# A two-layer decoder kernel: the keys and values of both cross attentions are projected inside the first attention

## Chip, cores and metric

The kernel runs on one core of one Trainium2 chip. The metric is the device time of one execution in microseconds (us). Before the change three runs took 1527.25, 1531.51 and 1533.62 us, median 1531.51.

## What is computed

Two decoder layers over `x` (2 batches, 512 tokens, 256 features) with a context `ctx` of 2 x 1024 tokens. Cut to what matters:

```python
x = x + attn16(LN(x))                 # layer 0, self: scores (1+dot)^2 / (0.1 + 1 - dot) of unit q and k
x = x + cross16(LN(x), ctx)           # layer 0, cross: 16 heads of 16, keys and values from ctx
x = x + moe_top2(LN(x))
x = x + local16(LN(x))                # layer 1, self: rope, a window of 128
x = x + cross8(LN(x), ctx)            # layer 1, cross: 8 heads of 64, keys and values from ctx
x = x + moe_hash(LN(x))
# cross16: k = ctx @ Wk + bk, v = ctx @ Wv + bv     cross8: k = ctx @ Wk, v = ctx @ Wv
```

The context is the same for both cross attentions and does not depend on `x`.

## The kernel before, in words

Every sublayer is a chain of stages, and a stage is one block in which each engine runs its own list; the next stage begins when all engines are through and SP has seen the DMAs that it waits for. The tiles of a stage carry its tag: `ya` is the first attention, `xa` the second (cross, 16 heads), `f` the first experts, `wa` the third attention (local), `c` the last (cross, 8 heads), `g` the last experts. `x` and the transposed context `ctxT` stay on chip; `xnT` holds the transposed normalised tokens and is free once a sublayer has projected them. A matrix product in single precision is done on a high and a low part, three matmuls for each block of 128 input features (`matmul3`, L93), so a projected block is six matmuls; the split is a ScalarE copy and a subtraction.

**Norm** (`stage_norm`, L198). SP loads the weights, VectorE and ScalarE normalise, split the weights (L265, L287) and then evacuate the transposed tokens (L269, L290). ScalarE waits for the first three weights (`to_split`) ahead of its first split, and the tokens' copies come behind.

**Projection** (`stage_project`, L308; attentions of 16 heads). For `ya` and `wa` the tokens' queries and keys are projected, and in `ya` normalised in 16 products on VectorE (L449), then transposed; for `xa` queries and keys are projected straight into 512-column chunks, four of queries and eight of keys. Each chunk is cut into three 16-bit parts by ScalarE, VectorE and POOL in turn (L404/L406, L472, L399, L492), and SP stores them to DRAM (L504); the values stay on chip. At its end SP waits for all stores (L507). `load_stacks` (L510) brings the parts back as stacks of 96 rows, for four heads at a time (a group), in three DMAs for queries and three for keys: three, two and one parts. A query part is broadcast with a leading step of zero. The first group's are issued by ScalarE at the projection's end, the rest by SP.

**Attention** (`stage_attend`, L523). There are eight groups of four heads (batch by batch). In `ya` a unit is two key tiles of one head against all queries, 1024 columns; 64 units. TensorE makes the scores (L699), ScalarE takes a logarithm and an exponential (L762, L765), VectorE adds (L832, the weights), and TensorE multiplies with the values six units later (L726) into one of two accumulators. VectorE ends a group with a copy, a shuffle and three steps of division (L841 to L856). TensorE may run three units ahead of the weights and ScalarE three (`probs_ready`). SP loads groups 1 to 3, then 4 to 7 as their slots come free, then blanks the expert slots in DRAM (`blank_slots`, L1320: two large writes and two of many 16-byte pieces). In `xa` and `wa` score maxima are taken ahead on VectorE (L817, L809), transposed to rows, and stored by SP into the stacks as two more rows (L602); the group's scores wait for that. POOL divides there (L635 to L638). `stage_out` (L879) multiplies with the output weights and adds to `x`: all eight tiles in `ya`, the second batch's four in `xa` and `wa`, where the first four are done among the units.

**The last attention** (`stage_wide`, L953). Eight pairs of heads, eight units each, 64 in all. An order is written out by hand (`side_tasks`): beside a unit's scores (L1100, L1101) and the values' product two units later (L1114) TensorE does the tasks of pairs to come:

```python
out += [("max", p + 1, k) for k in range(16 * i // 5, 16 * (i + 1) // 5) if i < 5]
if i == 6: out.append(("rows", p + 1, 0))
out += [("v", p // 2 + 1, 2 * (p % 2) + k) for k, at in enumerate((5, 7)) if i == at]
out += [(kind, p + 2, c) for kind, c, at in (("q", 0, 4), ("k", 0, 5), ("k", 1, 6)) if i == at]
```

Each task goes through one of three PSUM buffers, which TensorE takes in turn and VectorE frees in the same order: a query or key task is six matmuls, a value task twelve half as wide, all 16 maxima of a pair are reduced on VectorE (L1206), and `rows` transposes them (L1076), for which they must be combined (L1222). VectorE divides the pair before at unit 4, behind that unit's tasks (L1236 to L1238). POOL adds the weights up for the sums (L1043), ScalarE has the exponential (L1172) and two copies of each query and key block (L1154, L1160). Before the first scores stand the tasks of pair 0 (maxima, rows, four value tasks) and the projections of pair 1.

## Time and profile before

| | us |
|---|---|
| median of three runs | 1531.51 |
| the profiled execution | 1535.16 |
| its span, first to last instruction | 1533.4 |
| first attention `ya`: norm and projection / scores / output | to 81.5 / to 243 / to 257 |
| second `xa`: norm / projection / scores / output | to 270 / to 306.6 / to 557 / to 574 |
| third `wa`: scores begin / output ends | 870.5 / 996 |
| last `c`: norm / up to the first scores / scores / output | to 1010.8 / 1048.6 / 1283 / 1308 |

TensorE is busy for 1181.8 us of the span (77%), VectorE for 941.1 (61%), ScalarE for 719.9 (47%), POOL for 448.1 (29%). These are means over stages with different limits, so a stage has to be read by itself: which engine is busy there, at what granted TensorE clock (1.00 is 2.4 GHz, 0.50 is 1.2 GHz), and, where none is, what the next instruction waited for.

### The profile page before, as it was taken

The page shows a single profiled execution, that of the slowest core. Times are in us where ns is not written, and L with a number is a line of the kernel's source. Part 1 is how long each engine was busy: PE and PEld are TensorE (multiplying, and loading weights), DVE is VectorE, ACT ScalarE, POOL GpSimd, SP SyncE. Part 2 cuts the span into 40 slices and gives each one's busy share as a digit, 9 for nine tenths or more (in the row PEclk, how much of TensorE's full clock was granted, in tenths as well). Part 3 has the DMA queues.
Part 4 walks back from the last instruction along what each step waited for, and adds up shares of the span by engine and source line. Part 5 has one row for each costly group of instructions (what it writes and reads, how often), then busy time and mean ns, then how long its engine had stood idle before and what let it go on. Part 6 is the DMA issues. An engine that isn't in the chain of part 4 may idle for free. (4 is left out here: it accounts for less than half of the span.)

```text
span 1533.4 us, 21396 instructions
## 1 busy us (share of the span) xinstructions
PE 1181.8 (77%) x7228; PEld 767.0 (50%) x7228; DVE 941.1 (61%) x1751; ACT 719.9 (47%) x990; POOL 448.1 (29%) x386
## 2 busy tenths in 40 slices
PE   5456666769999968888856379659999997279995
PEld 4300004612223228788855257536555553179995
DVE  6647775468787715466648457267777582546664
ACT  3289992406665644344412225263555342444551
POOL 2310000361111123502253404423555464440014
PEclk9667777959999997999987679879999998689998
DMA  4331701441130003433231421010000000453324
GB/s 126 97 89 43 175 0 34 155 93 31 32 62 2 1 1 93 142 82 110 83 121 41 133 69 49 1 56 0 1 1 1 1 1 0 130 166 101 111 84 145
DMA packets 94145, 102.21 MB, mean 67 GB/s; under 512 B 15449, under 2 KB 83946, under 8 KB 93274
## 3 DMA queue, kind: packets, MB, share of 16 engines
q1 hardware_dynamic: 85195, 81.93, 19.1%
q0 software_dynamic: 4752, 13.09, 2.4%
q10 hardware_dynamic: 4095, 5.82, 1.4%
q8 instruction: 64, 1.05, 0.3%
q14 instruction: 39, 0.32, 0.1%
HBM read 72.47 MB, written 28.21 MB: 66 GB/s over the span
## 5 line engine op out<-in xcount | busy, mean ns | idle before, releaser
L817 DVE TENSOR_REDUCE xaa_mx<-xaa_side 128x1 f32<-128x512 f32 x256 | 157.7, 681 | 38.5 <-PE xaa_side L677 37.5
L755 ACT ACTIVATE xaa_probs<-xaa_sc 128x1024 f32<-128x1024 f32 x128 | 127.5, 1023 | 110.2 <-PE xaa_sc L699 109.8
L1043 POOL TENSOR_TENSOR c_total<-c_total,c_probs 128x1024 f32<-128x1024 f32 x48 | 117.2, 2443 | 73.5 <-ACT c_probs L1172 72.2
L832 DVE SCALAR_TENSOR_TENSOR yaa_probs<-yaa_sc,yaa_lnb 128x1024 f32<-128x1024 f32 x64 | 78.0, 1223 | 61.1 <-ACT yaa_lnb L765 61.1
L677 PE MATMUL xaa_side<-xa_kst,xa_qst 96*128 96x512 bf16 x256 | 102.7, 418 | 11.8 <-PEq L344 6.1
L1172 ACT ACTIVATE c_probs<-c_sc 128x1024 f32<-128x1024 f32 x64 | 65.6, 1024 | 94.5 <-PE c_sc L1101 94.1
L699 PE MATMUL yaa_sc<-ya_qst,ya_kst 96*128 96x512 bf16 x128 | 53.1, 511 | 66.8 <-DVE yaa_probs L832 48.5
L699 PE MATMUL xaa_sc<-xa_qst,xa_kst 98*128 98x512 bf16 x256 | 91.6, 387 | 15.2 <-issue 13.0
L1206 DVE TENSOR_REDUCE c_mx<-c_side 128x1 f32<-128x512 f32 x128 | 83.6, 686 | 21.8 <-PE c_side L1069 21.7
L677 PEld LDWEIGHTS xaa_side<-xa_kst,xa_qst 96*128 96x128 bf16 x256 | 25.3, 99 | 98.8 <-DVE xaa_mx L817 81.7
L765 ACT ACTIVATE yaa_lnb<-yaa_lnb,yat_peak 128x1024 f32<-128x1024 f32 x64 | 73.5, 1148 | 2.1
L699 PEld LDWEIGHTS yaa_sc<-ya_qst,ya_kst 96*128 96x128 bf16 x128 | 8.3, 106 | 130.6 <-DVE yaa_probs L832 95.0
L762 ACT ACTIVATE yaa_lnb<-yaa_sc,yat_one 128x1024 f32<-128x1024 f32 x64 | 70.1, 1096 | 0.0
L1114 PE MATMUL c_acc<-c_probs,c_v 128*64 128x512 f32 x256 | 68.6, 616 | 0.2
L726 PE MATMUL xaa_acc<-xaa_probs,xa_vaug 128*32 128x512 f32 x512 | 68.0, 604 | 0.4 <-ACT xaa_probs L755 0.4
L1917 POOL TENSOR_TENSOR f_cell_l<-f_raw,f_cell_h 128x768 fp32r<-128x768 f32 x18 | 33.1, 1842 | 117.9 <-ACT f_cell_h L2096 117.8
L635 POOL TENSOR_TENSOR xaa_den<-xaa_den,xaa_rec 128x512 f32<-128x512 f32 x8 | 10.2, 1277 | 194.3 <-ACT xaa_rec L772 194.3
L1961 PE MATMUL f_up<-f_cell_h,f_xs_h 128*128 x184 | 55.3, 300 | 10.5 <-POOL f_cell_l L1917 10.5
L1069 PE MATMUL c_side<-c_k,c_q 128*128 128x512 f32 x128 | 54.7, 462 | 8.4 <-DVE c_k L1199 8.4
L2103 ACT ACTIVATE f_act_t<-f_up 128x256 f32<-128x256 f32 x64 | 24.0, 376 | 78.9 <-PE f_up L1963 78.9
L1651 ACT ACTIVATE g_h<-g_up 128x512 f32<-128x512 f32 x44 | 26.2, 595 | 69.9 <-PE g_up L1550 69.9
L1497 POOL DMA_INDIRECT g_back<-g_work,g_ids x22 | 21.2, 965 | 124.7 <-DVE g_work L1766 120.2
(568 smaller groups left out, 3655.0 us busy)
## 6 DMA issues: line engine op xcount, KB each, us to landing
g_raw<-in_L_ffn_W SPq DMA_DIRECT2D x64, 256.0 KB, 3.5
f_raw<-in_L_ffn_w_gate SPq DMA_DIRECT2D x32, 128.0 KB, 2.3
f_raw<-in_L_ffn_w_up SPq DMA_DIRECT2D x32, 128.0 KB, 2.4
f_raw<-in_L_ffn_w_down SPq DMA_DIRECT2D x32, 128.0 KB, 2.4
xa_k_parts<-xap_kc SPq DMA_DIRECT2D x4, 768.0 KB, 3.5
xn<-f_sorted ACTq DMA_DIRECT2D x23, 130.0 KB, 2.2
f_sorted<-blank SPq DMA_DIRECT2D x1, 2944.0 KB, 16.0
g_rows<-g_sorted POOLq DMA_DIRECT2D x22, 130.0 KB, 2.5
```

The source lines that it names most:

```text
L677: last = nc.tensor.matmul(ps[:, :], qst[0:ROWS, h, qt * P:(qt + 1) * P], kst[0:ROWS, h, half * 512:(half + 1) * 512], start=True, stop=True)
L699: last = nc.tensor.matmul(ps[:, half * 512:(half + 1) * 512], kst[0:rows, h, kt * P:(kt + 1) * P], qst[0:rows, h, :], start=True, stop=True)
L726: last = nc.tensor.matmul(out[VW * j:VW * (j + 1), :], m.vaug[:, b * kt_n + kt, 4 * g + j, :], probs[:, (4 * quad + j) % PR, i * 512:(i + ...
L755: nc.scalar.activation(probs[:, u % PR, 0:cols], sc[u % NS][:, 0:cols], ACT.Exp, scale=float(D) ** -0.5).then_inc(probs_ready, 1)
L762: nc.scalar.activation(lnb[:, u % 3, :], sc[u % NS][:, :], ACT.Ln, bias=R.yat_one[:, 0:1], scale=-1.0)\
L765: nc.scalar.activation(lnb[:, u % 3, :], lnb[:, u % 3, :], ACT.Exp, bias=R.yat_peak[:, 0:1], scale=-1.0).then_inc(rec_done, 1)
L817: ins = nc.vector.tensor_reduce(out=out[:, i // 2 % 4, i // 8, i % 2:i % 2 + 1], in_=ps[:, :], op=ALU.max, axis=AX.X)
L832: nc.vector.scalar_tensor_tensor(out=probs[:, u % PR, :], in0=sc[u % NS][:, :], scalar=3.0 + YAT_EPS, in1=lnb[:, u % 3, :], op0=ALU.add, o ...
L1043: nc.gpsimd.tensor_tensor(out, probs[:, (u - 1) % PR, :] if kt == 1 else out, probs[:, u % PR, :], ALU.add).then_inc(summed, 1)
L1114: last = nc.tensor.matmul(acc[D1 * j:D1 * (j + 1), :], v[:, p // 2 % 2, kt, at:at + D1], probs[:, u % PR, j * 512:(j + 1) * 512], start=kt ...
L1172: nc.scalar.activation(probs[:, u % PR, :], sc[u % 2][:, :], ACT.Exp, scale=float(D1) ** -0.5)\
L1206: last = nc.vector.tensor_reduce(out=mx[:, p % 2, i // 8, i // 2 % 4, i % 2:i % 2 + 1], in_=ps[:, :], op=ALU.max, axis=AX.X)
```

## The change

1. **Later weights.** In `ya`'s projection SP also loads the key and value weights of `c` and the key weight and bias of `xa`; once `ya`'s value matmuls are done, ScalarE and POOL split them, the two of `c` (2048 columns in all) into `xnT`, ahead of their chunk work.
2. **Projections among `ya`'s units.** Forty tasks, at units 2, 3, 5, 6, 8, ... up to 60: eight of `xa`'s keys (parts, evacuated in two VectorE steps, finished on POOL), sixteen of `c`'s keys and sixteen of its values (one copy each). SP stores them to DRAM. One accumulator of `ya` makes room for one side buffer. POOL takes over the division. The output matmuls of `ya`'s first four tiles become tasks at units 46, 49, 52 and 55, and `stage_out` does four tiles.
3. **Order on SP in `ya`.** Stacks of groups 1 to 3, then `blank_slots`, then the stores of the tasks with the later stack loads between them.
4. **`xa`** has no key weight and no key chunks; SP loads the key stacks of groups 0 to 3 at the start of the projection.
5. **Stacks.** The key parts lie in DRAM in the opposite order, so that queries need no broadcast, and both sides of a stack DMA have 48, 32 or 16 rows as their first dimension.
6. **`c`** splits one weight instead of three. SP loads keys and values of the first pairs ahead of that weight, and later ones as buffers come free. A key task is no work for TensorE any more: ScalarE and VectorE split it from SBUF. Value tasks are gone. The maxima are dealt over six units instead of five.

```diff
 # stage_project, yat
+                    act.wait_ge(later_in, 16 * (3 + KE))
+                    act.wait_ge(v_mm, n_v)
+                    nc.scalar.activation(R.xnT.hi[:, :, :], wide_full[:, :, :], ACT.Copy).then_inc(later_high, 1)
...
+                    pool.wait_ge(later_high, 1)
+                    nc.gpsimd.tensor_tensor(R.xnT.lo[:, :, :], wide_full[:, :, :], R.xnT.hi[:, :, :].bitcast(FP32),
+                                            ALU.subtract)
...
+                if cross:
+                    for gr in range(G):
+                        load_stacks(sp, m, gr, "k")
 # load_stacks
-        for n, part in ((3, 0), (2, 1), (1, 2)):
-            src = dram[0:n, :, 4 * g:4 * g + 4, :] if stack is m.kst else \
-                dram[part:part + 1, :, 4 * g:4 * g + 4, :].broadcast_to([n, D, 4, dram.shape[3]])
-            sp.dma_start(stack[at:at + D * n, 4 * g:4 * g + 4, :], src).then_inc(m.stack_in[g], 16)
+        for n, q_from, k_from in RUNS:
+            lo = k_from if stack is m.kst else q_from
+            sp.dma_start(stack[at:at + D * n, 4 * g:4 * g + 4, :],
+                         dram[lo:lo + n, :, 4 * g:4 * g + 4, :].rearrange("c d h t -> (c d) h t"))\
+                .then_inc(m.stack_in[g], 16)
 # stage_attend
+                first, last = G * UPG + 14, G * UPG + 14 + 3 * ST
+                return [task for n, task in enumerate(later_tasks) if u == 2 + 3 * n // 2] + [
+                    ("out", 0, t) for t in range(ST) if u == first + 3 * t]
...
+                if yat:
+                    blank_slots(sp, R)
+                    for u in range(units):
+                        if u >= UPG and u % UPG == 0 and u // UPG - 1 + G < GR:
+                            load(u // UPG - 1 + G)
+                        for task in side_tasks(u):
+                            put_away(sp, *task)
...
-                if yat:
-                    blank_slots(sp, R)
...
+                    if kind == "parts":
...
+                        if n >= 2:
+                            dve.wait_ge(parts_out[n % 2], 16 * (n // 2))
+                        nc.vector.tensor_scalar(high, ps[:, :], bias, None, ALU.add).then_inc(later_step, 1)
+                        dve.wait_ge(later_step, n + 1)
+                        nc.vector.scalar_tensor_tensor(out=rest, in0=ps[:, :], scalar=bias, in1=high, op0=ALU.add,
+                                                       op1=ALU.subtract).then_inc(side_done, 1)
+                        return
+                    if kind in ("keys", "values"):
+                        at = later_tasks.index((kind, gr, i)) - n_parts
+                        if at >= 4:
+                            dve.wait_ge(later_out[at % 4], 16 * (at // 4))
+                        nc.vector.tensor_copy(later[:, at % 4, :], ps[:, :]).then_inc(side_done, 1)
+                        return
...
                     if yat:
+                        for _ in side_tasks(u + 1):
+                            side(n)
+                            n += 1
                         weights(u)
-                        if u >= 2 and after(u - 2) is not None:
-                            sums_after(after(u - 2))
                         continue
 # stage_wide
-            out += [("max", p + 1, k) for k in range(16 * i // 5, 16 * (i + 1) // 5) if i < 5]
+            out += [("max", p + 1, k) for k in range(16 * i // 6, 16 * (i + 1) // 6) if i < 6]
...
+                            last = nc.vector.tensor_tensor(k1[other, slot, at], kraw[own, p % 2, at],
+                                                           k1[own, slot, at].bitcast(FP32), ALU.subtract)
 # attention_wide: SP's list at the start of the norm stage
+            def early(sp):
+                for i in range(2):
+                    load_keys(sp, R, kraw, k_in, i)
+                for i in range(2):
+                    load_values(sp, R, v, v_in, i)
```

## Rows read from the trace of the kernel before

**Rows 1.** Windows: stretch, us, busy PE PEld DVE ACT POOL, clock, DMA share, GB/s

```profile
75.00:80.00 5.00, 0.00 (x0) 0.00 (x0) 0.00 (x0) 0.00 (x0) 0.00 (x0) 0.50 0.17 65
180.00:200.00 20.00, 12.84 (x56) 1.72 (x48) 14.65 (x17) 19.68 (x20) 0.00 (x0) 0.76 0.12 9
860.00:870.00 10.00, 0.00 (x0) 0.00 (x0) 0.00 (x0) 0.00 (x0) 0.00 (x0) 0.50 0.44 130
1000.00:1005.00 5.00, 2.96 (x14) 2.79 (x15) 2.64 (x11) 3.85 (x8) 0.00 (x0) 0.51 0.78 272
1100.00:1120.00 20.00, 19.98 (x85) 10.55 (x85) 14.65 (x23) 10.10 (x13) 11.45 (x5) 1.00 0.00 1
```

**Rows 2.** Timeline, first attention, VectorE: start, us, instruction, idle and releaser

```profile
220.98 1.23 DVE L832 SCALAR_TENSOR_TENSOR yaa_probs<-yaa_sc,yaa_lnb 128x1024 f32<-128x1024 f32 x1 [0.96 <-ACT yaa_lnb L765]
```

**Rows 3.** Timeline, first attention: VectorE; SPq issues a DMA

```profile
50.15 7.97 DVE L449 TENSOR_TENSOR yap_qk<-yap_qk,yap_lns 128x256 f32<-128x256 f32 x16
...
81.46 2.02 SPq L518 DMA_DIRECT2D ya_qst<-ya_q_parts  x3
...
153.92 0.42 SPq L1325 DMA_DIRECT2D f_sorted<-blank  x1
...
163.80 7.33 SPq L1325 DMA_DIRECT2D g_sorted<-blank  x1
```

**Rows 4.** Page, costliest groups: POOL in the last attention (busy, mean ns)

```profile
L1043 POOL TENSOR_TENSOR c_total<-c_total,c_probs 128x1024 f32<-128x1024 f32 x48 | 117.2, 2443 | 73.5 <-ACT c_probs L1172 72.2
```

**Rows 5.** Timeline: one head pair of the last attention

```profile
1123.16 0.40 PE L1100 MATMUL c_sc<-c_q,c_k 128*128 128x512 f32 x1
...
1124.66 1.39 DVE L1199 TENSOR_TENSOR c_q<-c_side,c_q 64x512 fp32r<-64x512 f32 x2 [1.11 <-ACT c_q L1154]
...
1125.61 1.08 PE L1114 MATMUL c_acc<-c_probs,c_v 128*64 128x512 f32 x4
...
1126.62 0.50 PE L95 MATMUL c_side<-ctxT_h,c_wkh 128*128 128x512 f32 x1
...
1126.99 2.77 POOL L1043 TENSOR_TENSOR c_total<-c_total,c_probs 128x1024 f32<-128x1024 f32 x1 [3.46 <-ACT c_probs L1172]
...
1127.53 2.77 DVE L1238 SCALAR_TENSOR_TENSOR xn<-c_acc_s,c_total 128x512 f32<-128x512 f32 x1
...
1128.11 0.40 PE L1100 MATMUL c_sc<-c_q,c_k 128*128 128x512 f32 x1
```

**Rows 6.** DMA issues: KB each, median us from issue to landing

```profile
g_sorted<-blank SPq DMA_DIRECT2D x1, 2816.0 KB, 18.9
...
ya_q_parts<-yap_qc SPq DMA_DIRECT2D x4, 384.0 KB, 2.6
```

**Rows 7.** Timeline: the stages around the second attention

```profile
256.16 0.42 DVE L898 TENSOR_TENSOR x<-x,yao_y 128x256 f32<-128x256 f32 x1 [1.31 <-PE yao_y L890]
...
277.86 1.17 POOL L492 TENSOR_TENSOR xap_qc<-xap_rest,xap_qc 128x512 bf16<-128x512 f32 x1 [0.21 <-ACT xap_qc L399]
...
300.61 0.76 DVE L426 TENSOR_TENSOR xa_vaug<-xap_v,xa_bv 128x256 f32<-128x256 f32 x2 [0.68 <-PE xap_v L97]
...
306.59 1.94 SPq L518 DMA_DIRECT2D xa_qst<-xa_q_parts  x3
...
329.65 1.29 SPq L602 DMA_DIRECT2D xa_qst<-xaa_neg  x2
```

**Rows 8.** Tile of the second attention's scores: ns min/median/max, first and last start

```profile
L699 PE MATMUL xaa_sc<-xa_qst,xa_kst x256: 376/380/634, 341.2 to 552.3; 98*128 98x512 bf16 x128
```

**Rows 9.** Timeline: third attention's start, last one's norm

```profile
877.09 3.74 DVE L823 COPY waa_mxm<-waa_mx 128x16 f32<-128x16 f32 x1
...
883.67 0.27 PE L671 MATMUL waa_side<-window,ident_b 128*128 128x128 bf16 x1 [7.62 <-DMA wa_kst<-wa_k_parts]
...
996.41 0.40 SPq L228 DMA_DIRECT2D c_wq<-in_L_xattn_Wq  x1
...
1003.55 1.04 ACT L287 ACTIVATE c_wqh<-c_wq 128x1024 fp32r<-128x1024 f32 x1
```

More of the change, by code:

```diff
@@ L194, in setup_work, with stage_norm @@
     return before, behind
-def stage_norm(nc, R, tag, loads=(), padded=None, splits=(), ahead=(), setup=None):
+def stage_norm(nc, R, tag, loads=(), padded=None, splits=(), ahead=(), setup=None, whole=3):
     with stage(nc, R, tag) as s:
@@ L210, in stage_norm @@
         to_split = s.sem("to_split")
-        n_split = min(3, len(loads)) if splits else 0
+        n_split = min(whole, len(loads)) if splits else 0
         scale_ready, normed_odd = s.sem("scale_ready"), s.sem("normed_odd")
@@ L317, in stage_project @@
     keys = kt_n * P
-    chunks = [(b, w, k, c) for b in range(B) for w, n in (("q", 1), ("k", keys // 512)) for k in range(KE)
-              for c in range(n)]
+    chunks = [(b, w, k, 0) for b in range(B) for w in ("q" if cross else "qk") for k in range(KE)]
     n_tok = 0 if cross else 2 * NT
@@ L505, in _ @@
                                          comp[:, :, b, k, :]).then_inc(stored, 16)
-                for stored in q_stored + k_stored:
+                for stored in q_stored + ([] if cross else k_stored):
                     sp.wait_ge(stored, 16 * KE)
@@ L1118, in _ @@
                 for n in range(len(before)):
-                    side(n)
+                    side(order[n])
                 n = len(before)
@@ L1137, in _, with side @@
                 copies = [0]
-                def side(n):
-                    kind, p, i = order[n]
+                def side(task):
+                    kind, p, i = task
+                    n = number.get(task)
                     if kind == "den":
@@ L1153, in side @@
                             own, slot = halves(j)[0], p % RP * 2 + j
-                            last = nc.scalar.activation(first[own, slot, at], side_ps[n % 3][own, :], ACT.Copy)
+                            last = nc.scalar.activation(first[own, slot, at], full[own, :], ACT.Copy)
                         last.then_inc(high_done, 1)
@@ L1164, in _ @@
                 for n in range(len(before)):
-                    side(n)
+                    side(order[n])
                 n = len(before)
@@ L1240, in _ @@
                 for n in range(len(before)):
-                    side(n)
+                    side(order[n])
                 n = len(before)
@@ L1247, in _ @@
                     for _ in side_tasks(p, i):
-                        side(n)
+                        side(order[n])
                         n += 1
```

294 lines of the change are left out of this document (197 added, 97 removed).

## The prediction, made before any run of the change

> **What bounds the kernel now.** The stages run one after the other, so each has its own bound. First the windows by stage, for busy shares and the granted clock. In the eight head pairs of the last cross attention TensorE is busy for 19.98 of 20 us at clock 1.00: it is the bound. In the first attention it is busy for 12.84 of 20 at clock 0.76, while ScalarE is busy for 19.68. Where two stages meet no engine works at all and the DMA engines drain a thin tail, 65 GB/s at a share of 0.17 in one, 130 GB/s in another [rows 1]. Then the instructions in order of time: in the first attention VectorE takes 1.23 us for a unit of weights and has then waited 0.96 for ScalarE, so a unit takes 2.19 us, two ScalarE passes [rows 2]. Last the DMA queue's own order, which decides what a new transfer stands behind [rows 3].
>
> **The first attention, projection.** ScalarE and POOL now split 2048 columns of later weights between the value matmuls and the normalising products, which take 7.97 us on VectorE from 50.15 [rows 3]. POOL pays 2443 ns for 1024 columns [rows 4], so 4.9 us. A VectorE operation whose inputs all lie in SBUF took 2.77 us instead of 0.69 (half of the pair that took 1.39) while POOL's addition ran, and ended just behind it [rows 5]. By the order of ScalarE's and POOL's work I put POOL's start 0.9 us ahead of the products (an estimate), so they wait 4.0, and the two splits of 256 columns cost 1.2: **+5.2**, bounds 0 and 6.1. The Trainium skill (SBUF — State Buffer, "Who interferes with whom") says that a VectorE instruction with two SBUF inputs and a GpSimd instruction that reads SBUF shut each other out for the whole instruction; the trace agrees (2.77 against 0.69 us). By that rule the new key subtractions of the last attention, whose two inputs both come to lie in SBUF, wait too; without it this +5.2 is 0. Next the tail: 325 KB in 75 to 80 us at 65 GB/s. With the stacks spread, at the 272 GB/s of the weight loads [rows 1], that takes 1.2 us: **-4.5** with what runs past 80, bounds 0 and -5.5.
>
> **The first attention, scores.** The new order of the SP queue matters most. It issues 18 stack loads (three took 2.02 us, so 12 at most; I take 11) [rows 3], then the blanking of the slots, moved up from the end, and only then stores. Before, blanking ran from 153.92 to the landing 18.9 us behind 163.80, 28.8 us [rows 3, 6]. The store of the first projected block is queued behind it and lands about 41 us after the stage's start. VectorE's third such block (unit 5, done ahead of unit 4's weights) reuses the first one's buffer and waits for that store. Behind the waiting instruction stand the weights of units 4 and on; ScalarE may run ahead by three units and stops before unit 7, which it would have begun at about 1.3 + 7 x 2.19 = 16.6 us. After the wait come two evacuations, the weights of unit 4 and two score matmuls, about 3.8 us: 41 + 3.8 - 16.6 = **+28.2**. A store usually lands 2.6 us after its issue [rows 6]; even if it could overtake the transfers, SP itself is held for 17.2 us (153.92 to 163.80 + 7.33) issuing them, which leaves 11 + 17 + 3 + 3.8 - 16.6, 18 us. Bounds 18 and 34.
>
> The 40 projections are six matmuls each, 1.49 us at full clock (1126.62 to 1128.11) [rows 5], 60 us in all, beside the scores. In 20 us TensorE had 12.84 x 0.76 = 9.8 us of work at full clock; 6.1 tasks add 9.1: 18.9 of 20, which fits above a clock of 0.94. VectorE has 14.65, gains 6.1 x 0.69 and loses the divisions (three of 0.69 in 8 units): 16.5. It fits without slack. There is one side buffer: evacuation, scores, six matmuls and weights chain to 6.3 or 7.0 us for three units against 6.57. That is some 2 us over the stage; the eight blocks with two VectorE steps and the ten units around the output matmuls cost about 3 each: **+8**, bounds 0 and 26. The division goes to POOL: at the end four operations of 512 columns at about 1.2 us instead of three of 0.69, **+2.7**. The output stage does four tiles instead of eight, 0.42 + 1.31 each [rows 7]: **-6.9**. The four moved tiles' matmuls are in the +8. Together **+32.7**.
>
> **The second attention.** One weight less is split, **-1**. Eight of twelve chunks go, each 1.17 + 0.21 us apart on POOL, 11.0 us; the wait for the key store goes too: values end at 301.4, the next stage begins at 306.59 [rows 7], 4.4 beside the 0.8 that a stage change takes. Of these 15.4 I take **-14.5**, as the query stores now stand behind 3.1 MB of key loads (12 us at 272 GB/s, from 270); bounds -11 and -15.4. The maxima's rows were issued at 329.65 + 1.29, and the first scores came at 341.2 [rows 8]: 10 us for 8 KB, behind stack loads. At 2.6 us they come at 333.5: **-7.7**, bounds 0 and -8.
>
> **The third attention** gets only the spread. 1.3 MB of tail at 130 GB/s become 4.8 us at 272, -5.2. TensorE's wait of 7.62 for the second group shrinks less: a small copy on VectorE took 3.74 us there, to 880.8, and the second group's maxima stand behind it, so of the time to 883.67 [rows 9] I count -3.3. Rows behind the stack loads, as above but with less queued, -2.5: **-11**, bounds -5 and -14.
>
> **The last attention.** Its norm stage now first loads 3.1 MB of keys and values. The query weight, 0.5 MB, is behind them: 3.7 MB at 272 GB/s is 13.5 us, so about 1011 where ScalarE began to split at 1003.55 [rows 9] without waiting. Two splits of three fall away (2.4 us): **+5**, bounds -2 and +8. Before the first scores four value tasks of 1.49 go; two of them stood ahead of the rows: **-3**, bounds 0 and -6.
>
> In a pair TensorE loses two key and two value tasks, 5.95 us; with all six pairs that have them, 36. But the maxima are now dealt over six units, and the last three of them come after the division in VectorE's order. From a pair: queries end on TensorE at 1123.16. VectorE evacuates them from 1124.66 to 1126.05, divides, the third step held by POOL until 1130.30 [rows 5], then reduces three maxima (2.1) and combines them, again beside POOL's next addition: 1133.1. TensorE reaches the row transposes, which need that, after two pairs of scores (1.9), the value product (1.0) and three maxima (0.75) with one short wait, at 1127.3. It stands 5.8 us there, with 0.7 in smaller waits 6.5. So five pairs lose 0.6 each, the first (no division) gains 3, the seventh (no projections) loses 3: **+3**, bounds -33 (no wait) and +8.
>
> **Sum**: 32.7 - 23.2 - 11 + 5 = +3.5 on the profiled execution's 1535.2, that is 1538.7. It lies 3.7 above the median of the three runs, 1531.5; against that **1535**.
>
> **Rivals.** A measurement tells about 0.5%, 7.7 us, from no change, 1523.8 to 1539.2.
> *The forecast (0.52)*: moved work and new waits cancel; its own range is 1522 to 1548.
> *The blocked store (0.08)*: VectorE's wait costs nothing because the stores get through. For it: DMA share 0.12 later in the stage [rows 1]. Against: one queue, in order. 1535 - 28 = 1507.
> *The pairs keep their gain (0.17)*: the division is not held by POOL at its new place and the maxima follow at once. The stall is then 6.5 - 4.4 = 2.1, so 3.8 x 6 = 23 us come off instead of 3 on: 1509. For it: TensorE is the bound there today.
> *Slower: the projections do not fit beside the scores (0.15)*: in the first attention TensorE stays at the clock of today. It decides below 0.94. At 0.76 to 0.85 the 18.9 us become 22 to 25 of 20 over some 57 units, 14 to 30 us, 18 more than the 8 above: 1553.
> *The loads don't spread (0.08)*: the tails stay, and the 4.5, 7.7 and 11 are lost: 1558.
>
> **How the numbers follow.** Faster: the two gaining rivals but for 0.02, and 0.10 of the forecast: 0.33. No change: 0.26 of the forecast and 0.06 of the rivals' edges: 0.32. Slower: the rest, 0.35. The range 1510 to 1556 leaves out about half of each rival at its end, 0.18 in all.
>
> **What would show it.** Right: VectorE idle for 25 us or more once, some 12 us into the first attention's scores, released by a DMA of the stored parts; the normalising products about 13 us instead of 8; first scores of the second attention within 4 us of the rows' issue; a wait of the query weight's split on its DMA; in a pair, TensorE idle before the row transposes for 5 us with the maxima behind a long third division step. Wrong: no such idle time in the first attention, clock 0.8 or less there with ScalarE waiting on scores, or a pair of 25 us.

## The result, and the profile after

The changed kernel takes 1549.66 us (median of four runs, 1545.66 to 1553.45) against 1532.57 for the kernel before: a ratio of 1.0114, 95% interval 1.0091 to 1.0138. It is **slower by 1.1%**, a small change, though the interval leaves out 1. The range of the prediction (1510 to 1556) holds it, the number 1535 lies 14.7 us below it, and the forecast's own range (1522 to 1548) misses it by 1.7 us. So the sum is to be taken apart.

First and last scores of the four attentions cut both executions into stretches. In the views by tile the two times behind the count are the first and the last start. The kernel before (the second attention is in [rows 8]):

```profile
L699 PE MATMUL yaa_sc<-ya_qst,ya_kst x128: 376/596/634, 81.5 to 224.7; 96*128 96x512 bf16 x128
...
L695 PE MATMUL waa_sc<-wa_qst,wa_kst x128: 219/272/421, 897.3 to 972.1; 98*128 98x256 bf16 x96, 98*128 98x128 bf16 x32
...
L1100 PE MATMUL c_sc<-c_q,c_k x128: 387/395/504, 1048.7 to 1280.3; 128*128 128x512 f32 x128
```

The changed kernel:

```profile
L795 PE MATMUL yaa_sc<-ya_qst,ya_kst x128: 376/389/650, 79.9 to 265.3; 96*128 96x512 bf16 x128
...
L795 PE MATMUL xaa_sc<-xa_qst,xa_kst x256: 376/380/634, 357.7 to 568.8; 98*128 98x512 bf16 x128
...
L791 PE MATMUL waa_sc<-wa_qst,wa_kst x128: 219/273/421, 900.5 to 973.9; 98*128 98x256 bf16 x96, 98*128 98x128 bf16 x32
...
L1215 PE MATMUL c_sc<-c_q,c_k x128: 387/396/797, 1044.9 to 1295.6; 128*128 128x512 f32 x128
```

Two more cuts come from its timeline: the last addition of the first attention's output (before: 256.16, [rows 7]), and the order of the last norm's loads on the SP queue, with ScalarE's split of the query weight:

```profile
293.26 0.42 DVE L1002 TENSOR_TENSOR x<-x,yao_y 128x256 f32<-128x256 f32 x1 [1.30 <-PE yao_y L994]
...
997.19 0.40 SPq L227 DMA_DIRECT2D c_wq<-in_L_xattn_Wq  x1
...
998.55 0.82 SPq L1386 DMA_DIRECT2D c_kraw<-c_keys  x2
...
1004.34 1.04 ACT L286 ACTIVATE c_wqh<-c_wq 128x1024 fp32r<-128x1024 f32 x1
```

| stretch | before, us | after, us | change | forecast |
|---|---|---|---|---|
| start to the first attention's first scores | 81.5 | 79.9 | -1.6 | +5.2 - 4.5 = +0.7 |
| from there to the end of its output | 174.7 | 213.4 | +38.7 | +32.0 |
| to the second attention's first scores | 85.0 | 64.4 | -20.6 | -23.2 |
| to the third's first scores | 556.1 | 542.8 | -13.3 | -11 |
| to the last one's first scores | 151.4 | 144.4 | -7.0 | +5 - 3 = +2 |
| its scores, first to last | 231.6 | 250.7 | +19.1 | +3 |
| to the end of the span | 253.1 | 254.8 | +1.7 | 0 |
| sum | 1533.4 | 1550.4 | +17.0 | +3.5 |

Three large stretches come out within a quarter of their forecast. The misses are the pairs of the last attention (16 us), its start (9) and the first attention's scores (7).

**The first attention.** VectorE's 16 products take 12.64 us where they took 7.97 [rows 3], beside POOL's split; and the blanking stands in SP's queue ahead of the stores, with VectorE idle for 27.74 us until a store has landed:

```profile
48.92 4.50 POOL L500 TENSOR_TENSOR xnT_l<-yap_wide_full,xnT_h 128x2048 fp32r<-128x2048 f32 x1 [6.95 <-ACT xnT_h L399]
...
49.64 12.64 DVE L457 TENSOR_TENSOR yap_qk<-yap_qk,yap_lns 128x256 f32<-128x256 f32 x16
...
88.84 0.42 SPq L1471 DMA_DIRECT2D f_sorted<-blank  x1
...
101.71 6.98 SPq L1472 DMA_DIRECT2D g_sorted<-blank_f  x1
...
108.73 19.68 SPq L645 DMA_DIRECT2D xa_k_parts<-yaa_later_k  x4
...
120.01 0.75 DVE L894 TENSOR_SCALAR yaa_later_k<-yaa_side,ya_bk_cross 128x512 bf16<-128x512 f32 x1 [27.74 <-DMA xa_k_parts<-yaa_later_k]
```

**The last attention.** The wait that was forecast at 5.8 us ahead of the row transposes is there, 5.61 us: the division's third step is held (2.71 instead of 0.69 us), then come three maxima, then their combination.

```profile
1126.33 2.71 DVE L1362 SCALAR_TENSOR_TENSOR xn<-c_acc_s,c_total 128x512 f32<-128x512 f32 x1
...
1129.07 1.89 DVE L1330 TENSOR_REDUCE c_mx<-c_side 128x1 f32<-128x512 f32 x3
...
1130.99 0.80 DVE L1346 TENSOR_TENSOR c_mxm<-c_mx 128x8 f32<-128x8 f32 x1
...
1131.93 2.68 PE L1191 MATMUL c_side<-ident,c_mxm 128*1 128x128 f32 x16 [5.61 <-DVE c_mxm L1346]
...
1134.54 1.97 PE L1229 MATMUL c_acc<-c_probs,c_v 128*64 128x512 f32 x4
```

The windows (columns as in [rows 1]) show what was not forecast. The granted clock is 1.00 while TensorE is busy, falls to 0.63 on average in the six us with the wait, and is 0.50 (1.2 GHz) for the 5.5 us behind it, in which TensorE is busy all the time: 16 transposes take 2.68 us and a value product 1.97, which took 1.47 and 1.08 where the clock was up ([rows 5] has the product). In the first attention, by contrast, the projections lift the clock to 1.00, from 0.76 in the stretch of [rows 1].

```profile
140.00:160.00 20.00, 16.60 (x84) 7.50 (x82) 15.74 (x20) 18.71 (x19) 7.17 (x7) 1.00 0.43 132
...
1104.00:1122.00 18.00, 17.95 (x71) 8.50 (x70) 10.11 (x16) 7.41 (x8) 11.32 (x5) 1.00 0.26 88
...
1126.00:1132.00 6.00, 0.39 (x3) 0.10 (x2) 5.87 (x7) 5.78 (x9) 4.83 (x2) 0.63 0.01 1
...
1132.00:1137.50 5.50, 5.50 (x23) 2.54 (x23) 3.94 (x6) 0.00 (x0) 0.00 (x0) 0.50 0.00 0
```

### The profile page after: what moved, and what is told of

It is laid out like the page before. It is cut to its first block and busy times, and to the rows that moved or that the text cites. A ratio compares the mean times of both kernels' runs of the same rounds, so it can differ in the third digit from the quotient of the medians.

```text
span 1550.4 us, 21430 instructions
## 1 busy us (share of the span) xinstructions
PE 1175.9 (76%) x7132; PEld 767.7 (50%) x7132; DVE 939.7 (61%) x1747; ACT 712.4 (46%) x973; POOL 494.2 (32%) x429
## 5 line engine op out<-in xcount | busy, mean ns | idle before, releaser
L946 DVE SCALAR_TENSOR_TENSOR yaa_probs<-yaa_sc,yaa_lnb 128x1024 f32<-128x1024 f32 x64 | 77.0, 1218 | 18.8 <-ACT yaa_lnb L862 14.4
L1229 PE MATMUL c_acc<-c_probs,c_v 128*64 128x512 f32 x256 | 72.8, 650 | 0.2
L1184 PE MATMUL c_side<-c_k,c_q 128*128 128x512 f32 x128 | 58.1, 474 | 17.7 <-DVE c_k L1315 7.9
L795 PE MATMUL yaa_sc<-ya_qst,ya_kst 96*128 96x512 bf16 x128 | 40.6, 404 | 25.5 <-DVE yaa_probs L946 13.3
L1215 PE MATMUL c_sc<-c_q,c_k 128*128 128x512 f32 x128 | 56.0, 437 | 1.5 <-DVE c_q L1336 1.5
```

The costliest lines, as they stand in the source:

```text
L795: last = nc.tensor.matmul(ps[:, half * 512:(half + 1) * 512], kst[0:rows, h, kt * P:(kt + 1) * P], qst[0:rows, h, :], start=True, stop=True)
L946: nc.vector.scalar_tensor_tensor(out=probs[:, u % PR, :], in0=sc[u % NS][:, :], scalar=3.0 + YAT_EPS, in1=lnb[:, u % 3, :], op0=ALU.add, o ...
L1229: last = nc.tensor.matmul(acc[D1 * j:D1 * (j + 1), :], v[:, p // 2 % 2, kt, at:at + D1], probs[:, u % PR, j * 512:(j + 1) * 512], start=kt ...
```

## The experiments

Times are medians; "c" is the last attention's scores, first to last start in the run's own trace: 231.6 us in the kernel before, 250.7 in the changed one. Ratios are against the kernel before on the same chip.

| run | us | ratio (95%) | c, us |
|---|---|---|---|
| a1_blank_early | 1521.3 | 0.9927 (0.9902 to 0.9952) | 250.7 |
| a2_max_five | 1543.2 | 1.0058 (1.0038 to 1.0078) | 245.3 |
| a3_divide_late | 1542.2 | 1.0061 (1.0040 to 1.0081) | 246.8 |
| a4_keep_busy | 1568.4 | 1.0225 (1.0202 to 1.0249) | 269.7 |
| b1_no_lock | 1505.7 | 0.9819 (0.9778 to 0.9860) | 210.8 |
| b2_keys_on_pool | 1520.2 | 0.9906 (0.9877 to 0.9934) | 246.6 |
| b3_spread_alone | 1497.0 | 0.9755 (0.9715 to 0.9795) | 231.6 |
| b4_keys_earlier | 1508.7 | 0.9833 (0.9799 to 0.9867) | 236.5 |
| c1_keys_split_early | 1469.6 | 0.9586 (0.9549 to 0.9622) | 205.5 |
| c2_split_early_six | 1502.8 | 0.9789 (0.9751 to 0.9827) | 241.6 |
| d1_split_on_vector | 1461.5 | 0.9542 (0.9518 to 0.9565) | 205.4 |
| d2_outputs_back | 1466.7 | 0.9577 (0.9552 to 0.9601) | 205.3 |

### The blanking's place in the queue

```diff
 # a1: stage_project, yat, SP, behind the loads of the later weights
+                    blank_slots(sp, R)
 # stage_attend, yat, SP
-                    blank_slots(sp, R)
```

> The changed kernel, with only the blanking of the expert slots moved: SP issues it in the first attention's projection, where its queue stands idle from 28.8 us (the last load of the later weights) to 64.8 us (the first store), instead of ahead of the stores among the scores. Theory (the stores stand behind the blanking in SP's queue): VectorE's wait of 27.74 us at the third key block goes but for 1 to 2 us, since the first store can then be issued as soon as POOL has its parts, about 11 us into the scores; the time falls by 26 to 30 us, to about 1522. Rival (the wait is for the buffers of the parts themselves, for POOL's long start of 10 us in that stage, or for the transfers of the stack loads): a wait of 10 us or more stays, and the time falls by less than 18 us, to 1532 or more.

Measured: 28.4 us less than the changed kernel. SP's queue and VectorE's third key block:

```profile
28.73 1.03 SPq L1471 DMA_DIRECT2D f_sorted<-blank  x1
...
41.59 5.81 SPq L1472 DMA_DIRECT2D g_sorted<-blank_f  x1
...
91.59 11.17 SPq L646 DMA_DIRECT2D xa_k_parts<-yaa_later_k  x4
...
94.94 0.75 DVE L894 TENSOR_SCALAR yaa_later_k<-yaa_side,ya_bk_cross 128x512 bf16<-128x512 f32 x1 [3.36 <-DMA xa_k_parts<-yaa_later_k]
```

The first store is issued at 91.59 instead of 108.73, and of the wait 3.36 us are left (1 to 2 were expected). The theory holds, and the rival that the stores get through falls. In the two traces the first attention's scores take 159.9 us instead of 185.4, 25.5 less; the rest lies in other stretches, and the runs do not say why.

### The stack loads alone

```diff
 # b3: the kernel before, load_stacks (the key parts stored in opposite order)
-        for n, part in ((3, 0), (2, 1), (1, 2)):
+        for n, q_from, k_from in ((3, 0, 0), (2, 0, 1), (1, 0, 2)):
...
+            src = dram[lo:lo + n, :, 4 * g:4 * g + 4, :].rearrange("c d h t -> (c d) h t")
```

> The kernel before, with only the new form of the stack loads: key parts in the opposite order in DRAM, no broadcast, 48, 32 or 16 rows as the first dimension on both sides. Theory (the loads were drained by few of the 16 engines, and that delayed three attentions): the first attention's scores begin 5 us earlier, the second's 4 to 8 us closer behind their rows, the third stage loses 13 to 15 us, together 22 to 28 us: about 1507. Rival (what the third attention gained in the changed kernel came from work that stood elsewhere in the queue, and the second's from the missing key chunks): less than 10 us, above 1522.

Measured: 37 us less than the kernel before, more than either theory said. By tile, its first scores:

```profile
L699 PE MATMUL yaa_sc<-ya_qst,ya_kst x128: 376/606/634, 74.9 to 218.0; 96*128 96x512 bf16 x128
...
L699 PE MATMUL xaa_sc<-xa_qst,xa_kst x256: 376/380/634, 321.1 to 532.0; 98*128 98x512 bf16 x128
...
L695 PE MATMUL waa_sc<-wa_qst,wa_kst x128: 219/272/417, 861.2 to 933.8; 98*128 98x256 bf16 x96, 98*128 98x128 bf16 x32
...
L1100 PE MATMUL c_sc<-c_q,c_k x128: 387/395/504, 1011.0 to 1242.6; 128*128 128x512 f32 x128
```

Against the kernel before, the first attention's scores begin 6.6 us earlier; from there to the second's first scores it is 13.5 us less, from its last to the third's first 15.8 less (345.0 to 329.2), and the third's own scores take 2.2 less. The loads of a group now run at 253 GB/s and a DMA share of 0.77 where 65 GB/s and 0.17 stood [rows 1]:

```profile
70.00:75.00 5.00, 0.13 (x1) 0.14 (x2) 0.00 (x0) 0.17 (x1) 0.00 (x0) 0.50 0.77 253
```

The Trainium skill (DMA: Bandwidth & Descriptors, "Rules for kernel authors") says that a copy uses at most as many engines as its outermost dimension has steps, a leading broadcast of step zero included. The trace agrees: with 3, 2 or 1 in front the share was 0.17, with 48, 32 or 16 it is 0.77. So the whole rest of the change costs 52.7 us (1549.7 less 1497.0), though it takes TensorE work out of the pairs, where TensorE was the bound.

### Order and clock: three experiments on the pairs

```diff
 # a2: side_tasks
-            out += [("max", p + 1, k) for k in range(16 * i // 6, 16 * (i + 1) // 6) if i < 6]
+            out += [("max", p + 1, k) for k in range(16 * i // 5, 16 * (i + 1) // 5) if i < 5]
 # a3: VectorE's list, six units kept
-                    if i == 4 and p >= 1:
+                    if i == 5 and p >= 1:
                         divide(p - 1)
 # a4: TensorE, "rows", ahead of the wait for the maxima
+                        if p >= 2:
+                            for _ in range(22):
+                                nc.tensor.matmul(ps[:, :], q1[:, p % RP * 2, 0:P], k1[:, p % RP * 2, 0:512],
+                                                 start=True, stop=True)
```

> The changed kernel, with only the maxima of the last attention dealt over five units again instead of six, so that all of a pair's maxima stand ahead of the division in VectorE's list. Theory (TensorE waits for the combined maxima because the last three stand behind the division, and comes out of the wait at half clock): six waits of 5.4 to 5.6 us go, and with each some 2.9 us in which the row transposes, the value product and the next scores run at half speed: 6 x 8.5 = 51 us, to about 1499; if VectorE, at some 23 us of work in a pair of 25, then becomes the limit, 40 us, to 1510. Rival (the wait is the price of the missing key and value tasks: TensorE is simply early and would wait for VectorE in any order): the wait moves to another instruction and the time stays within 10 us of 1550.

> The changed kernel, maxima over six units as it has them, but VectorE divides the pair before one unit later, behind the last maxima instead of ahead of them. Theory (it is the division's place in VectorE's list, with its third step held by POOL's addition, that makes the maxima late): the maxima are combined right behind the query's subtraction, the wait before the row transposes shrinks from 5.6 to about 1.4 us, the clock stays up, and the time falls by 35 to 45 us, to about 1509. Rival (the number of maxima behind the query projection is what counts, wherever the division stands): the wait stays at 4 us or more and the time falls by less than 15 us, to 1535 or more.

> The changed kernel, with 22 matmuls that nobody reads put ahead of the row transposes in the six pairs that wait there: 22 x 0.233 us = 5.1 us of work inside a wait of 5.4 to 5.6 us, into the buffer that the transposes then overwrite. Nothing that the pairs compute changes. Theory (the wait costs twice, once as idle time and once because the granted clock is 0.50 for some 5.5 us behind it): the row transposes take 1.5 instead of 2.7 us again, the value product 1.1 instead of 2.0, the clock of these stretches is 1.00, and the time falls by 6 x 2.9 = 17 us, to about 1532, although TensorE does more work. Rival (the slower pairs come from the wait alone): the time stays at 1550, or rises by up to 3 us.

**a2 and a3 fail.** They give 6.5 and 7.5 us instead of 40 to 51 and 35 to 45. The wait before the transposes is gone in a2, and another has taken its place, before the pair's first scores:

```profile
1129.46 2.75 DVE L1362 SCALAR_TENSOR_TENSOR xn<-c_acc_s,c_total 128x512 f32<-128x512 f32 x1
...
1132.24 3.44 DVE L1315 TENSOR_TENSOR c_k<-c_kraw,c_k 64x512 fp32r<-64x512 f32 x2
...
1135.71 1.38 DVE L1336 TENSOR_SCALAR c_q<-c_side 1x512 fp32r<-1x512 f32 x2
...
1137.15 0.80 PE L1215 MATMUL c_sc<-c_q,c_k 128*128 128x512 f32 x1 [4.28 <-DVE c_q L1336]
```

The transposes are early now, and VectorE's copy of the rows (L1336) stands behind the division and a pair of key subtractions that take 3.44 us. In the changed kernel the same subtractions (L1315) are hardly held, 727 ns each, because POOL has run out of work while TensorE waits:

```profile
L1315 DVE TENSOR_TENSOR c_k<-c_kraw,c_k 64x512 fp32r<-64x512 f32 x24 | 17.4, 727 | 2.6 <-ACT c_k L1275 2.1
```

So there are two waits one behind the other, and taking the first away only uncovers the second. In a3 both are left in part: 1.9 us on average before the transposes, 2.9 before the first scores.

**a4 does not fill the wait, and still tells its price.** The time was to fall by 17 us and rose by 18.8. The matmuls write into a side buffer that VectorE frees only with the last maxima, so they begin 3.5 us into the wait, at half clock, and take 7.93 us:

```profile
1129.67 7.93 PE L1189 MATMUL c_side<-c_k,c_q 128*128 128x512 f32 x22 [3.51 <-DVE c_mx L1334]
...
1137.53 1.48 PE L1195 MATMUL c_side<-ident,c_mxm 128*1 128x128 f32 x16
...
1138.93 1.08 PE L1233 MATMUL c_acc<-c_probs,c_v 128*64 128x512 f32 x4
...
1130.00:1136.00 6.00, 6.00 (x16) 4.67 (x16) 3.00 (x5) 1.74 (x3) 1.63 (x1) 0.55 0.00 0
...
1136.00:1142.00 6.00, 6.00 (x36) 2.97 (x34) 2.74 (x4) 0.82 (x1) 0.00 (x0) 1.00 0.00 0
```

They push the transposes from 6.0 us behind the last score to 11.75, 5.75 later. But the clock is up again then: the transposes take 1.48 and the product 1.08 us, and from the transposes to the second product it is 3.54 us instead of 6.27. The half clock thus costs **2.7 us a pair**, and 6 x (5.75 - 2.73) = 18.1 us is what the run lost (18.8). Whether a filler that ends inside the wait would pay was not tried.

### What VectorE is held by

```diff
 # b1: a2, and POOL
+                    if kt in (4, 5, 6):
+                        nc.gpsimd.memset(ones[0:1, 0:1], 1.0).then_inc(summed, 1)
+                        continue
 # b2: a1 and a2, and POOL behind its additions of units 5 and 6 (VectorE's subtraction left out for p >= 2)
+                        for j in range(2):
+                            last = nc.gpsimd.tensor_tensor(k1[other, slot, at], kraw[own, q % 2, at],
+                                                           k1[own, slot, at].bitcast(FP32), ALU.subtract)
 # b4: a1 and a2, side_tasks
-            out += [(kind, p + 2, c) for kind, c, at in (("q", 0, 4), ("k", 0, 5), ("k", 1, 6)) if i == at]
+            out += [(kind, p + 2, c) for kind, c, at in (("k", 0, 1), ("k", 1, 3), ("q", 0, 4)) if i == at]
```

> The kernel with maxima over five units, in which POOL leaves out its additions of units 4, 5 and 6 of each pair (a write of one element stands in their place and signals as they did); so three of the eight key tiles are missing from the sums by which the outputs are divided. Those are the additions beside VectorE's third division step (2.75 us) and its two key subtractions (3.44 and 2.67 us a pair of instructions). Theory (VectorE's instructions with two inputs in SBUF cannot run while POOL's additions run, and the key subtractions became such instructions when their input moved from PSUM to SBUF): the division step takes 0.7 us, a pair of key subtractions 1.4 us, TensorE's waits of 4.3 us before a pair's first scores and of 1.7 us behind them are gone, with them the half clock behind the waits, some 8 us a pair: from 1543 to about 1494. Rival (VectorE simply has too much to do, or the division's wait for ScalarE sets the time): the steps shorten by less than 1 us and the time stays above 1530.

> The changed kernel with the blanking moved into the first attention's projection, the maxima over five units, and the key subtractions of pairs 2 to 7 done by POOL itself, behind its additions of units 5 and 6, so that they can't be shut out by them and don't stand in VectorE's list. Without the last step the two moves together should give 1543 - 28 = 1515. Theory (the key subtractions on VectorE, held by POOL, make the next pair's rows late): the wait before a pair's first scores falls from 4.3 to under 1 us, that for the keys goes, the clock stays at 1.00: 6 x 8 = 48 us less, to about 1468. Rival (POOL, with 17 us of additions and 5 us of subtractions in a pair of 25, gets late and holds ScalarE's exponentials or the keys): the time stays above 1500.

> As the kernel before it in this list but one (blanking moved, maxima over five units), with the key subtractions left on VectorE and moved from units 5 and 6 to units 1 and 3 of each pair, where they stand among the maxima. They are held by POOL's additions there too. Theory (VectorE's list, lengthened by the lock to some 27.5 us a pair, is the limit wherever the key subtractions stand, but here no wait for rows is added to it): a pair takes 28 us instead of 34, and the time falls from 1515 to about 1475. Rival (only their place ahead of the rows matters): a pair takes 25 us and the time falls to 1460; or (each held step stalls TensorE's three side buffers by itself): it stays above 1500.

**b1** shows the cause. Without POOL's three additions the third division step takes 0.69 us and the pair of key subtractions 1.39, a pair of heads 27.1 us instead of 34.3 (from row transposes to row transposes), c 34.5 us less than in a2. The time fell by 37.5 us where 49 were expected; a wait of 1.7 us for the second key half stays in each pair.

```profile
1089.13 0.69 DVE L1365 SCALAR_TENSOR_TENSOR xn<-c_acc_s,c_total 128x512 f32<-128x512 f32 x1
...
1089.85 1.39 DVE L1318 TENSOR_TENSOR c_k<-c_kraw,c_k 64x512 fp32r<-64x512 f32 x2
```

In the kernel before, the key subtraction took one input from PSUM and was not held: 24 of them take 689 ns on average.

```profile
L1199 DVE TENSOR_TENSOR c_k<-c_side,c_k 64x512 fp32r<-64x512 f32 x24 | 16.5, 689 | 8.2 <-ACT c_k L1154 7.9
```

The rule of the Trainium skill that the prediction cited (SBUF — State Buffer, "Who interferes with whom") says both, that an instruction with two inputs in SBUF contends with one of POOL's that reads SBUF, and that one with a single input, outside the two-port modes, does not; the traces agree: 1.41 us each on average and 2.87 at most in a2, 0.69 in the kernel before.

**b2** fails, 5 us above the 1515 that a1 and a2 add up to: with the subtractions behind POOL's additions, the keys come late, and TensorE waits for POOL.

```profile
PE c_side L1200 <- POOL c_k L1172: 28.7, 5, 5.9
```

**b4** (its text counts from b2, without POOL's subtractions) gains 6 us where 40 were expected, and its rival, above 1500, holds; c is 236.5, with waits of 12.0 us in all for ScalarE, whose key copies (2.5 us) stand between its exponentials, and of 8.1 for VectorE's maxima. So neither POOL nor the two places tried on VectorE takes the key subtractions without a wait.

### The split where the engine is idle

```diff
 # c1: a1 and a2; first attention, POOL, for each key block
+                    nc.gpsimd.tensor_copy(high, later[:, n % 4, :]).then_inc(key_high, 1)
+                    nc.gpsimd.tensor_tensor(low, later[:, n % 4, :], high.bitcast(FP32), ALU.subtract).then_inc(key_low, 1)
 # load_keys: from DRAM into the tiles that the scores read
+        for tile, rows, part in ((k1, own, 0), (k1, other, 1), (k2, own, 0)):
+            sp.dma_start(tile[rows, slot, :].bitcast(FP32), R.c_k[b, g, part][own, :]).then_inc(k_in[p % 2], 16)
 # c2: the same with the maxima over six units
```

> The changed kernel with the blanking in the projection, the maxima over five units, and the split of the last attention's keys moved to where POOL is idle: in the first attention POOL writes a high and a low part of each key block, SP stores both, and the last attention loads them straight into the tiles that the scores read (1.5 MB a pair instead of 0.5), with no key copies on ScalarE and no key subtractions on VectorE. What is computed stays the same. Theory (a pair takes 34 us because VectorE's key subtractions and division are shut out by POOL's additions while TensorE waits): with the key subtractions gone only the division's third step is held (2 us), a pair takes 26 to 27 us, the last attention's scores take 205 to 215 us (246 with the subtractions on POOL, 211 without POOL's three additions), and the time falls from 1515 to about 1482. Rival (the pairs then wait for the keys' larger loads, or the first attention slows down by the extra stores): scores of the last attention above 230 us, or of the first above 170 us, and a time above 1500.

> The kernel of the run before in this list, with the maxima over six units, as the changed kernel has them. Theory (two waits of about the same length lay one behind the other: the maxima behind the division, and the rows behind the division and the key subtractions): the one before the row transposes, 5.6 us with half clock behind it, is there in full, a pair takes 33 us and the time stays at about 1520, so that neither cure does anything alone and both together give 35 to 40 us. Rival (the key subtractions are the whole cause): the six units cost less than 10 us against the five.

Measured: c1 1469.6 us, c 205.5, as forecast (205 to 215), a pair of heads 24.3 to 25.9 us; the time came out 12 below the estimate, and the stretch from the third attention's last scores to the last one's first ones shrank by 10.5 (70.9 us in a1, 60.4 in c1, without key copies and subtractions ahead of them). TensorE is busy for 24.19 of 25 us at clock 1.00; a pair's first scores wait for 0.8 to 1.7 us, and once, for the first output products, it waits 2.4. The first attention's scores did not suffer (157.7 us against 159.9 in a1).

```profile
1100.00:1125.00 25.00, 24.19 (x113) 12.18 (x111) 18.74 (x26) 10.90 (x14) 16.47 (x8) 1.00 0.41 106
...
PE c_sc L1249 <- DVE c_q L1370: 6.3, 6, 1.7
```

In c2 the wait before the transposes is back:

```profile
PE c_side L1225 <- DVE c_mxm L1380: 29.4, 8, 5.4
```

c is 241.6, 9.1 us less than in a1 for the key split alone; a2 had 5.4 less for the order alone; both together 45.2. Neither cure does much for the pairs by itself. (c2's time, 1502.8, is 17 below the 1520 expected: the stretch ahead of its first scores is 62.0 us, 8.9 less than in a1.)

### Two terms of the first attention

```diff
 # d1: c1; the low parts of the later weights taken from POOL's list, put at the end of VectorE's
+                    nc.vector.tensor_tensor(R.xnT.lo[:, :, :], wide_full[:, :, :], R.xnT.hi[:, :, :].bitcast(FP32),
+                                            ALU.subtract)
 # d2: d1; side_tasks and stage_out
-                return [task for n, task in enumerate(later_tasks) if u == 2 + 3 * n // 2] + [
-                    ("out", 0, t) for t in range(ST) if u == first + 3 * t]
+                return [task for n, task in enumerate(later_tasks) if u == 2 + 3 * n // 2]
...
-        stage_out(nc, R, tag, m.outT, w_out, range(ST, NT))
+        stage_out(nc, R, tag, m.outT, w_out, range(0 if kind == "yat" else ST, NT))
```

> The kernel with the keys split early (c1), in which the low parts of the later weights are taken by VectorE at the end of its list in the first projection instead of by POOL ahead of its chunk work. Theory (the 16 normalising products, 12.64 us instead of 7.97, were shut out by POOL's 4.50 us subtraction of 2048 columns): with no POOL instruction beside them they take 8.0 us again, the subtractions find VectorE idle behind its last chunk, the first attention's scores begin 4 to 5 us earlier, and the time falls by as much, from 1469.6 to about 1465. Rival (the products are slow for another reason: the later loads into the same memory, or ScalarE's copies): they stay above 12 us, and VectorE's added work makes the time equal or up to 3 us longer.

> As the run before it in this list, and the output products of the first four tiles are taken out of the first attention's units and put back into the output stage, which then does eight tiles. Theory (beside the value projections there is no room on TensorE: the units from 46 on take 8.9 us longer with four output tiles among them than the same units without projections took before): the scores shorten by 6 to 9 us, the output stage is longer by 4 x 1.73 = 6.9 us, and the time stays within 3 us. Rival (the moved tiles are hidden, and the slow units come from the value projections): the scores stay as long, and the time rises by 5 to 7 us.

**d1**: the products are back at 7.97 us, the scores begin 4.8 us earlier (80.0 in c1), and the subtractions lie where VectorE was idle. The time is 8 us lower than c1's; 5 of them are this, the rest lies within the spread of the two groups of runs.

```profile
49.26 7.97 DVE L457 TENSOR_TENSOR yap_qk<-yap_qk,yap_lns 128x256 f32<-128x256 f32 x16
...
66.93 3.01 DVE L486 TENSOR_TENSOR xnT_l<-yap_wide_full,xnT_h 128x2048 fp32r<-128x2048 f32 x1
...
L824 PE MATMUL yaa_sc<-ya_qst,ya_kst x128: 376/386/651, 75.2 to 232.5; 96*128 96x512 bf16 x128
```

**d2**: the scores take 149.9 us instead of 157.3, 7.4 less, and from the first product of the output stage to its last addition it is 17.0 us instead of 9.7, 7.2 more. The medians differ by 5 us in d1's favour, but the two intervals overlap and the profiled spans are 1460.1 and 1460.6: moving the tiles gains at most a little.

```profile
L823 PE MATMUL yaa_sc<-ya_qst,ya_kst x128: 376/384/650, 77.1 to 227.0; 96*128 96x512 bf16 x128
```

d1 beats both kernels: 4.6% under the one before, 88 us under the changed one.

## Why the prediction was right or wrong

**In the range, in part by luck.** The upper end of the range, 1556, stood for two rivals, projections that do not fit at a low clock and loads that do not spread, and neither came about; the time lies there for a reason that no term and no rival had. The sum's own misses cancel in part, too: +16.1 in the pairs and +6.7 in the first attention's scores and output against -9 at the last norm.

**Right.** The lock in the first projection (+5.2; 4.67 measured, and d1 gives it back). The blocked store (+28.2; a wait of 27.74 us in the trace, 28.4 less time in a1, 25.5 of it in the scores of the two traces); it landed 40 us after the stage's start, where 41 were forecast. The division's tail (+2.7; from last score to first output product 15.7 and 19.0, +3.3) and the shorter output stage (-6.9; -6.8). The second attention (-23.2; -20.6), with its first scores 1.2 us behind the issue of the rows where it was 10.3 (2.6 forecast). In the pairs, the place and size of the wait (5.8; 5.61).

**The step that failed** is the one in the pairs that sets 6.5 us of waits against 5.95 us of work removed and concludes that a pair loses 0.6. It took the work behind the wait at full clock. From the fourth row transposes to the fifth it was 30.50 us and is 33.75:

```profile
1129.13 1.47 PE L1076 MATMUL c_side<-ident,c_mxm 128*1 128x128 f32 x16
...
1159.63 1.47 PE L1076 MATMUL c_side<-ident,c_mxm 128*1 128x128 f32 x16
...
1165.68 2.67 PE L1191 MATMUL c_side<-ident,c_mxm 128*1 128x128 f32 x16 [5.61 <-DVE c_mxm L1346]
```

That is 3.25 us longer where 0.6 was forecast, and the 2.7 between them is what a4 shows: TensorE at 1.2 GHz behind the wait. Six such waits make 16.4 us, about what lies between +3 and +19.1, but pair by pair the agreement is looser. From transposes to transposes the five pairs with a division and projections are 2.1, 2.9, 3.3, 1.7 and 2.4 us longer, 9.2 above their 5 x 0.6; the seventh is 5.2 longer (forecast 3). The first is 1.4 longer where 3 less were forecast: there the scores themselves start at half clock (0.50 from 1040.7 to 1047.0, with waits of 5.3, 1.3 and 1.5 us just before), where the kernel before had its value tasks and 1.00. A wait of this length costs itself and then the clock.

**A misread list.** The +5 of the last norm stood on the 3.1 MB of keys and values being ahead of the query weight in SP's queue. They are behind it, and point 6 of the change has it the wrong way round as well: the weight is issued at 997.19, the keys from 998.55 on. The split starts without a wait at 1004.34. The stretch fell by 7.0 instead of rising by 2. A second reading was short: the 17.2 us for which SP issues the blanking leave out its fourth write, from 171.57 to 176.08 in the kernel before, which makes 22.2; in the changed kernel the four take 19.9.

**Sizes that were off.** The 40 projections (+8): a1, where the blocked store is out of the way, has scores of 159.9 us against 143.2, +16.7. Counted in eights of units, from the start of ScalarE's first step to that of the eighth after it, the four eights with plain tasks alone take 18.7 to 19.3 us where they took 18.6 or 18.7 before, so they cost next to nothing (0.8 together) and the clock of 1.00 holds; the first two, with the parts, cost 3.9 and 3.6 (3.4 of them the rest of the store's wait); the last two, with or behind the output tiles, 6.7 and 2.2. The forecast had 3 for the last two; d2, without the tiles, takes 18.7 us for the first of them again and 7.4 less in all. That TensorE had no room for the tiles, with 18.9 of 20 us taken by the prediction's own count, is a likely reason and was not tested by itself. The spread of the loads: 4.5, 7.7 and 11 forecast for the first three attentions, 23.2 in all; in b3 6.6, 13.5 and 18.0, and the whole kernel is 37 faster.

**The rivals.** The slower one (the projections do not fit because TensorE's clock stays low) named the right sign, and with 1553 a time close to the measured one, but by the wrong cause: the clock rose to 1.00. That the loads don't spread is refuted by b3. That the pairs keep their gain was given 0.17 for the case that the division is not held; it is held, and b1 and c1 show that the gain (26 us in c1 against the kernel before) is there to be had: in b1 nothing on VectorE is held, in c1 the division's third step still is (2.74 us), but the key subtractions are gone and the maxima stand ahead of it. The rule that points at the second wait, that the new key subtractions are held as well, stands in the prediction and was not priced; in the changed kernel it costs next to nothing (727 ns each), since the first wait comes before it.

**What stays open**: how the 12 us by which b1 falls short of its expectation divide, where a1 gained what it gained outside the first attention's scores, and what the last 3 us between c1 and d1 are.

## What to carry to other kernels

When work is moved off the engine that bounds a stage, look up which instruction's input moves from PSUM to SBUF, and which engine runs beside it: a subtraction that was free beside POOL became one that POOL shuts out. Price a wait of TensorE with the clock behind it, and expect a second wait behind the first: test the cures together, since either alone showed little here. And look at the form of a DMA before its place: the new access pattern of the stack loads took 37 us off by itself.

## What the runs showed of the hardware that was not expected

- TensorE's clock fell inside a wait of 5.6 us after being at 1.00 throughout, and stayed at 0.50 for 5.5 us of full work behind it: 2.7 us for each such wait. Waits of 2.0 to 2.4 us before the row transposes went both ways: the 16 transposes behind them took 2.47 us in the changed kernel's first pair and 2.59 in a3's, and 1.47 to 1.73 in a3's later ones.
- A store issued right behind the blanking had landed 11.3 us later (108.73 to 120.01) where 2.6 is usual [rows 6]; the DMA share was 0.88 or more until then, so other transfers were still under way.
- Two subtractions of 64 x 512 on VectorE took 1.39 us with an input in PSUM, 1.39 with both in SBUF and no addition of POOL beside them (b1), and 3.44 beside POOL's additions, one every 3.6 us there (a2): they were held for longer than they take.
- A copy of 128 x 16 on VectorE, in the third attention, took 3.74 us before the change (877.09 to 880.83) and 0.17 each later time; a fill of 6.92 us on POOL had ended at 880.80. In the changed kernel it is 3.98 us, again ending 0.03 behind that fill.
